# The expert mix of a decoder layer with its router logits turned round and its search laid over partitions

### What does this kernel compute?

```python
xn = layernorm(x)                               # 4096 x 512
S = softmax(xn @ router_w + router_b)           # 16 experts
G, idx = top_k(S.T, 256)                        # per expert, its 256 best tokens
out = xn[idx] @ expert_w + expert_b             # one expert_w for all experts
y = zeros.at[idx].add(G[..., None] * out)
x = x + y
```

### What does the change do?

Tokens go in groups of four tiles. The high parts of all tiles stay in SBUF (`hi`), the low parts in a ring of four groups. The logits of a group are made transposed, 12 products with the (zero-padded) router weights stationary and 512 tokens moving, then turned back by four small transposes; the softmax goes group by group. 20 of the 32 expert products run in the logits phase, lagging the tiles, and write over the high parts they have used. The other 12 run in the search, 6 matmuls a round, with the bias as a 13th product. The probabilities are transposed once, so that a partition is a pair (group, expert) and a row has 512 tokens. A round is then one compare with the count accumulated, one product with a 128 x 128 matrix `same` that sums the groups of an expert, and three VectorE operations on one column. Ranks of ties and the coefficients are made in this layout by products. The reciprocal square root is made on VectorE with a seed and four Newton steps. GpSimd only sets constants. The result is written over `x2`, and all loops are unrolled.

```diff
+            sp.dma_start(rw[:, :, :], router_w.rearrange("(c p) n -> p c n", p=P)).then_inc(s_rw, 16)
+            sp.dma_start(rb[:, :], router_b.rearrange("(e a) -> e a", a=1)).then_inc(s_b, 16)
             sp.dma_start(ew[:, :, :], expert_w.rearrange("(c p) n -> p c n", p=P)).then_inc(s_w, 16)
...
+        def z_after(n):
+            return min(EARLY, max(0, (n - 5) * EARLY // (TILES - 2)))
...
+            def logits(g):
+                pe.wait_ge(s_lo, CB * g + CB)
...
+                    for w, x in ((rwp[0], hi[:, g, c, :]), (rwp[1], hi[:, g, c, :]), (rwp[0], lo[:, g % LORING, c, :])):
+                        last = nc.tensor.matmul(LB[:, :], w[:, c, :], x, start=(k == 0), stop=(k == 3 * CB - 1))
...
+            for n in range(TILES + 3):
+                if n < TILES:
+                    transposes(n)
+                if n >= 5 and n % CB == 1:
+                    logits(n // CB - 1)
+                if n >= 6 and n % CB == 2:
+                    logit_rows(n // CB - 1)
+                for m in range(z_after(n), z_after(n + 1)):
+                    expert(m)
...
+            for r in range(BITS):
+                late_matmuls(r)
+                pe.wait_ge(s_cnt, r + 1)
+                nc.tensor.matmul(CN[:, 0:1], same[:, :], count[:, r % 2:r % 2 + 1], start=True, stop=True).then_inc(s_sum, 1)
...
+            for n in range(TILES + 3):
+                if n < TILES:
+                    split(n)
+                if n == 0:
+                    act.wait_ge(s_w, 16)
+                    nc.scalar.activation(flat(ewp[0][:, :, :]), flat(ew[:, :, :]), ACT.Copy).then_inc(s_ewhi, 1)
...
+            def z_keep(n):
+                dve.wait_ge(s_z, n + 1)
+                dve.wait_ge(s_lg, n // CB + 1)
+                nc.vector.tensor_tensor(zview(n), wide(ZB[n % 2][:, :]), wide(eb[:, :]), ALU.add).then_inc(s_ze, 1)
...
+            for r in range(BITS):
+                this, other = cand[:, r % 2:r % 2 + 1], cand[:, 1 - r % 2:2 - r % 2]
+                nc.vector.tensor_scalar(taken, pt, this.bitcast(F32), 0.0, ALU.is_ge, ALU.add,
+                                        accum_out=count[:, r % 2:r % 2 + 1]).then_inc(s_cnt, 1)
+                nc.vector.tensor_tensor(other, this, bits[:, r + 1:r + 2], ALU.bitwise_or).then_inc(s_srch, 1)
+                dve.wait_ge(s_sum, r + 1)
+                nc.vector.tensor_scalar(add[:, :], CN[:, 0:1], float(TOPK), float(1 << (BITS - 1 - r)), ALU.is_lt,
+                                        ALU.mult).then_inc(s_srch, 1)
+                dve.wait_ge(s_srch, 3 * r + 3)
+                nc.vector.tensor_tensor(other, other, add[:, :], ALU.bitwise_xor).then_inc(s_srch, 1)
+                dve.wait_ge(s_srch, 3 * r + 4)
...
+            dve.wait_ge(s_ze, EARLY)
+            dve.wait_ge(s_zl, TILES - EARLY)
+            for n in range(TILES):
+                nc.vector.scalar_tensor_tensor(wide(x2[:, n, :]), zview(n), coef[:, n // CB, n % CB:n % CB + 1], wide(x2[:, n, :]),
+                                               ALU.mult, ALU.add).then_inc(s_out, 1)
```

More of the change, by code:

```diff
@@ L1044, in sem @@
             return ctx.enter_context(nc.semaphore(name))
-        TE = TILES * E
         BITS = 30
-        PER = TE // 4
-        z = sb("z", [P, TILES, D], F32)
+        GROUPS = TILES // CB
+        EARLY = 20
+        LORING = 4
+        spot_of_hi = -(-nc.sbuf_base // 32) * 32
+        hi = sb("fhi", [P, GROUPS, CB, 512], F32R)
+        z = nc.alloc_sbuf_tensor_at("fz", [P, GROUPS, CB, 512], F32, offset=spot_of_hi)
+        lo = sb("flo", [P, LORING, CB, 512], F32R)
         ew = sb("ew", [P, CB, D], F32)
@@ L1051, in expert_mix @@
         ewp = [sb(f"ewp{i}", [P, CB, D], F32R) for i in range(2)]
+        pt, taken, equal = (ew[:, k, :] for k in range(3))
+        lt = ew[0:E, 3, :]
         rw = sb("rw", [P, CB, E], F32)
-        rwp = [sb(f"rwp{i}", [P, CB, E], F32R) for i in range(2)]
+        rwp = [sb(f"rwp{i}", [P, CB, P], F32R) for i in range(2)]
         eb = sb("eb", [P, D], F32)
-        rb = sb("rb", [P, E], F32)
-        tmp = sb("rs_tmp3", [P, 2, TILES], F32)
+        ebp = sb("ebp", [P, D], F32R)
+        pick = sb("fpick", [P, P], F32R)
@@ L1057, in expert_mix @@
+        rb = sb("rb", [E, 1], F32)
+        var = sb("var3", [P, TILES], F32)
         rstd = sb("rstd3", [P, TILES], F32)
+        half = sb("half3", [P, TILES], F32)
+        seed = sb("seed3", [P, TILES], I32)
         xn = sb("xn3", [P, 2, D], F32)
[L1059 to L1074, removed]
+        prob = sb("prob", [P, CB, GROUPS, E], F32)
@@ new lines, in expert_mix @@
+        rmax = sb("rmax", [P, CB], F32)
+        rsum = sb("frsum", [P, CB], F32)
+        rinv = sb("rinv3", [P, CB], F32)
+        eqt = sb("eqt", [P, CB, P], BF16)
+        count = sb("count", [P, 4], F32)
+        cand = sb("cand", [P, 2], I32)
+        add = sb("add", [P, 1], I32)
+        bits = sb("bits", [P, BITS + 1], I32)
+        limit = sb("limit", [P, 2], F32)
+        coef = sb("coef", [P, GROUPS, CB], F32)
+        rep = sb("rep", [E, GROUPS, E], F32)
+        same = sb("same", [P, P], F32)
@@ L1075, in expert_mix @@
+        before = sb("before", [P, P], F32)
+        group = sb("fgroup", [P, GROUPS], F32)
         TR = [pb(f"f_tr{i}") for i in range(2)]
@@ L1108, in _ @@
             sp.dma_start(eb[:, :], expert_b.rearrange("(a n) -> a n", a=1).broadcast_to([P, D])).then_inc(s_b, 16)
-            sp.dma_start(rb[:, :], router_b.rearrange("(a n) -> a n", a=1).broadcast_to([P, E])).then_inc(s_b, 16)
-            def turn(b):
+            for b in range(B):
                 sp.wait_ge(s_out, 2 * b + 2)
-                sp.dma_start(ov[bass.ds(b, 1)].rearrange("o p t d -> (o p) t d"),
-                             z[:, bass.ds(2 * b, 2), :]).then_inc(s_st, 16)
-            turns(sp, B, turn)
+                sp.dma_start(ov[b], x2[:, 2 * b:2 * b + 2, :]).then_inc(s_st, 16)
@@ L1116, in _ @@
             sp.wait_ge(s_st, 16 * B)
[L1118 to L1131, removed]
+        @block.gpsimd
@@ new lines, in _ @@
+        def _(pool):
+            for i in range(2):
+                nc.gpsimd.memset(rwp[i][:, :, :].bitcast(F32), 0.0).then_inc(s_zero, 1)
+                pool.wait_ge(s_zero, i + 1)
+            nc.gpsimd.memset(pick[:, :].bitcast(F32), 0.0).then_inc(s_zero, 1)
+            pool.wait_ge(s_zero, 3)
+            for i in range(2):
+                nc.gpsimd.memset(pick[XD * i:XD * i + 1, :].bitcast(F32), 1.0).then_inc(s_zero, 1)
+                pool.wait_ge(s_zero, i + 4)
+            nc.gpsimd.memset(group[:, :], 1.0).then_inc(s_zero, 1)
+            pool.wait_ge(s_zero, 6)
+            nc.gpsimd.affine_select(out=group[:, :], in_=group[:, :], compare_op=ALU.is_ge, fill=0.0, base=0,
+                                    pattern=[[-E, GROUPS]], channel_multiplier=1).then_inc(s_mask, 1)
+            pool.wait_ge(s_mask, 1)
+            nc.gpsimd.affine_select(out=group[:, :], in_=group[:, :], compare_op=ALU.is_ge, fill=0.0, base=E - 1,
+                                    pattern=[[E, GROUPS]], channel_multiplier=-1).then_inc(s_mask, 1)
+            pool.wait_ge(s_same, 2)
+            pool.wait_ge(s_mask, 2)
+            nc.gpsimd.affine_select(out=before[:, :], in_=same[:, :], compare_op=ALU.is_ge, fill=0.0, base=-1,
+                                    pattern=[[1, P]], channel_multiplier=-1).then_inc(s_mask, 1)
@@ L1133, in _, with transposes @@
         @block.tensor
         def _(pe):
-            pe.wait_ge(s_wlo, 2)
-            def product(out_bank, t, w):
+            def transposes(n):
+                pe.wait_ge(s_xn, n + 1)
+                if n >= 2:
+                    pe.wait_ge(s_lo, n - 1)
+                for c in range(CB):
+                    last = nc.tensor.transpose(TR[n % 2][:, c * P:(c + 1) * P], xn[:, n % 2, c * P:(c + 1) * P], ident[:, :])
+                last.then_inc(s_tr, 1)
+            def logits(g):
+                pe.wait_ge(s_lo, CB * g + CB)
+                if g == 0:
+                    pe.wait_ge(s_rwlo, 1)
+                if g:
+                    pe.wait_ge(s_lt, g)
@@ L1143, in product, with logit_rows @@
                         k += 1
[L1144 to L1150, removed]
+                last.then_inc(s_lg, 1)
+            def logit_rows(g):
+                pe.wait_ge(s_lt, g + 1)
+                for i in range(CB):
+                    t = CB * g + i
+                    last = nc.tensor.transpose(LG[:, t * E:(t + 1) * E], lt[:, i * P:(i + 1) * P], ident[0:E, 0:E])
+                last.then_inc(s_ltt, 1)
@@ L1151, in transposes, with expert_parts @@
+            def expert_parts(n):
+                g, i = spot(n)
+                parts = []
                 for c in range(CB):
-                    last = nc.tensor.transpose(TR[t][:, c * P:(c + 1) * P], xn[:, t, c * P:(c + 1) * P], ident[:, :])
-                last.then_inc(s_tr, 1)
-            def logits(n, t, more2):
```

(192 more changed lines are left out.)

162 lines of the change are left out of this document (35 added, 127 removed).

### What does the profiler show before the change?

One profiled execution on the slowest core, in us unless ns is written; L12 is line 12 of the kernel. 1 busy time (PEld: TensorE's weight loads), 2 busy tenths in 40 slices (PEclk: granted clock), 3 DMA queues, 4 the chain that ended last, 5 costly groups with the idle time before them and its releaser, 6 DMA issues. The chain is left out here.

```text
span 2913.9 us, 40038 instructions
## 1 busy us (share of the span) xinstructions
PE 2703.7 (93%) x13726; PEld 2042.1 (70%) x13726; DVE 1800.4 (62%) x3515; ACT 1032.8 (35%) x2543; POOL 948.0 (33%) x786
## 2 busy tenths in 40 slices
PE   3699999999999999999999999995999999979873
PEld 2588888888888888888888888884444444439752
DVE  7466556655655566656665666654776776633588
ACT  3222222332222322222232222222577777753321
POOL 2111111421111222211132111112578887760263
PEclk9999999999999999999999999998899999985697
DMA  8421112321221223211232113103776677610003
GB/s 313 170 78 68 58 58 96 122 73 58 73 102 58 91 69 116 73 58 58 87 130 73 58 59 114 60 30 121 183 189 193 175 186 185 186 41 0 0 0 115
DMA packets 165202, 289.98 MB, mean 100 GB/s; under 512 B 11680, under 2 KB 78240, under 8 KB 162976
## 3 DMA queue, kind: packets, MB, share of 16 engines
q1 hardware_dynamic: 165024, 287.66, 31.5%
HBM read 194.81 MB, written 92.27 MB: 99 GB/s over the span
## 5 line engine op out<-in xcount | busy, mean ns | idle before, releaser
L439 PE MATMUL pj<-xnt,whi 128*128 128x512 f32 x2048 | 704.2, 405 | 15.8 <-DMA xnt<-xt_scratch 15.8
L519 ACT ACTIVATE pr<-sc,nmx 128x128 f32<-128x128 f32 (+1 forms) x512 | 210.6, 416 | 934.3 <-DVE nmx L591 934.3
L394 POOL TENSOR_TENSOR qt<-rot,swp 128x512 f32<-128x512 f32 x128 | 166.1, 1298 | 1126.5 <-DVE swp L572 1126.5
L439 PEld LDWEIGHTS pj<-xnt,whi 128*128 128x128 f32 x2048 | 385.7, 188 | 108.0 <-DMA xnt<-xt_scratch 16.2
L990 DVE TENSOR_REDUCE xnmx<-xsc 128x1 f32<-128x512 f32 x512 | 336.7, 685 | 163.6 <-PE xsc L810 160.7
L439 PE MATMUL pj<-xnt,wlo 128*128 128x512 f32 x1024 | 398.8, 389 | 0.0
L780 POOL TENSOR_TENSOR xprt<-xprt 128x512 f32<-128x512 f32 x256 | 320.2, 1280 | 116.3 <-PE xob L830 63.2
L436 PE MATMUL pj<-whi,xnt 128*128 128x512 f32 x1024 | 351.7, 405 | 0.0
L932 ACT ACTIVATE xprt<-xst 128x512 f32<-128x512 f32 x512 | 290.7, 595 | 112.5 <-PE xst L819 109.1
L570 DVE TENSOR_TENSOR rot<-pj,trig 128x512 f32<-128x512 f32 x256 | 177.0, 691 | 226.3 <-PE pj L439 226.3
L591 DVE TENSOR_REDUCE nmx<-sc 128x1 f32<-128x128 f32 (+1 forms) x512 | 158.6, 352 | 177.4 <-PE sc L465 172.9
(11 more groups left out here) (155 smaller groups left out, 4615.6 us busy)
## 6 DMA issues: line engine op xcount, KB each, us to landing
xnt<-xt_scratch SPq DMA_DIRECT2D x64, 1024.0 KB, 8.0
x_scratch<-xio SPq DMA_DIRECT2D x64, 512.0 KB, 3.6
xio<-x_scratch SPq DMA_DIRECT2D x48, 512.0 KB, 4.1
qst<-sq_scratch SPq DMA_DIRECT2D x96, 256.0 KB, 5.0
kst<-sk_scratch SPq DMA_DIRECT2D x96, 256.0 KB, 5.7
xt_scratch<-parts SPq DMA_DIRECT2D x16, 1024.0 KB, 4.7
sq_scratch<-qp SPq DMA_DIRECT2D x32, 512.0 KB, 8.0
sk_scratch<-kp SPq DMA_DIRECT2D x32, 512.0 KB, 4.7
```

The lines of the kernel that those rows point to most:

```text
L394: nc.gpsimd.tensor_tensor(qk["QK".index(kind)][h][:, :, :].rearrange("p b n -> p (b n)"), rot[r % 2][:, :], swp[r % 2][:, :], ALU.add).the ...
L439: last = nc.tensor.matmul(bank[:, :], wpart[:, w, i * HD:(i + 1) * HD], moving, start=(k == 0), stop=(k == 3 * CB - 1))
L519: nc.scalar.activation(pr[:, a % 4, lo:hi], SC[a % 2][:, lo:hi], ACT.Exp, bias=nmx[:, a % 4, t:t + 1], accum_out=rsum[:, a % 4, t:t + 1]). ...
```

### What were the times without the change?

| | |
|---|---|
| time, median of 3 runs | 2922.05 us (2916.3 to 2922.57) |
| profiled execution: its time, its span | 2915.57 us, 2913.9 us |
| PE busy, of the span | 2703.7 us (93%) |
| DVE busy | 1800.4 us (62%) |
| ACT busy | 1032.8 us (35%) |
| POOL busy | 948.0 us (33%) |

### What happened to the run time?

Run time went down by 3.5%.

The kernel after takes 2818.41 us (median of 4 runs, 2815.54 to 2820.72) against 2919.97 us before, a ratio of 0.9653 with a 95% interval of 0.9642 to 0.9665: 101.6 us or 3.5% less. The profiled execution's span is 2813.8 us against 2913.9, so 100.1 us less. The expert mix, counted from its first load, is 298.9 us of that before and 198.1 after.

A forecast was written before the change was run, and what follows sets the result against it. The prediction took TensorE at clock 0.50 to bound the logits phase and VectorE, slowed beside GpSimd, the search. Savings 7 + 3 + 8 + 60 + 5 = 83 us, taken as 76, gave 2846 us, range 2826 to 2878.

The forecast's parts named there:

- A new round of 1.8 to 2.2 us, thirty of them 62 us: Search: one compare 0.69 us, a count product about 0.5, two tiny operations about 0.2 each, plus hand-overs; 60 us less.
- 60 us saved in the search: Search: thirty shorter rounds, about 62 us in all, replace a VectorE-bound window of 122 us holding 29 rounds.
- 7 us taken off the sum of 83 for stalls that the rows didn't show: Whole expert mix: gain taken as 76 us instead of 83, for unseen stalls in in-order queues and unrolled code.
- The dense stream lifts the clock, and the phase with 20 expert tiles takes some 100 us, 6 to 8 less: Logits phase: logits fall from 75 to 22 us, experts add 54, transposes cost 31 or about half at full clock.
- 3 us at the start by loading the router first and dropping waits: Start of the expert mix: loading the router first and dropping waits saves about 3 us.
- 8 us by the softmax in groups: Ahead of the search: softmax done by groups saves about 8 us.
- 5 us in the tail: Behind the search: the tail loses about 5 us, while the 32 closing operations stay.
- Six expert products fit beside a round: Search: six expert products, 1.4 us, fit beside each round of 1.8 to 2.2 us.
- The rival that TensorE stays at 0.50, 2962 us: Logits phase takes 185 us, 77 more; 3.5 us rounds save only 21, the rest 16; given little chance (slower: 0.03).

### Why was the prediction right and where it was wrong?

The forecast was 2846 us, 76 less than the kernel before, with a range of 2826 to 2878; measured were 2818.41, 101.6 less. The direction and the main mechanism (a shorter search round, and a full clock in the logits phase) held. The size did not: the time lies 8 us below the range.

**Main cause of the outcome.** The search went from 4.26 to 1.63 us a round, and its 29 rounds behind the first gave 78.3 of the 100.1 us between the two traces. Three things make up the 2.63 us a round, taken away one after the other: with GpSimd's work alone taken out of the old kernel the round was 3.06 us (1.20 less, and the time 37.5 us less); with eight of the twelve expert products gone as well it was 2.39 us (0.67 less, 63.1 us less in all); the new layout, a row of 512 tokens for each (group, expert) with the count accumulated by the compare, makes it 1.63 (0.76 less). The order matters: with the products cut and GpSimd left in, the round fell by only 0.30 us, since VectorE's waits for GpSimd covered TensorE's queue and the clock fell to 0.50 besides.

**A new round of 1.8 to 2.2 us, thirty of them 62 us: mis-sized, and this is the step that failed.** The prediction summed compare (0.69), count product (0.5) and two small operations (0.2 each) to 1.6 us and laid hand-overs between the engines on top; its 62 us are 2.07 us a round, so 0.48 for them. The round measured 1.62 us from compare to compare: 0.75 for the compare, 0.48 from its end to the first small operation (the count product with the hand-overs on both sides), twice 0.16 for the small operations and 0.07 behind them. The hand-overs were all but contained in the 0.5 already set for the count product. Thirty rounds are 49 us, 13 less than forecast.

**60 us saved in the search: 78.3 measured.** Beside those 13 us, the prediction set 30 new rounds against a window of the old trace that holds about 29 old ones (1.6 us), and that window of 122 us began some 4 us into them: they took 125.5 us. That makes the 18.3.

**7 us taken off the sum of 83 for stalls that the rows didn't show: none came.** TensorE was busy 88.45 of 89.40 us in the logits phase and 41.85 of 42.00 us in the first 26 rounds of the search. These 7 and the 18.3 are the 25 us by which the forecast fell short, as the smaller terms nearly cancel.

**The dense stream lifts the clock, and the phase with 20 expert tiles takes some 100 us, 6 to 8 less: the result is right, the reason is too coarse.** The phase ran at clock 1.00 from about 2637 us on. From its transposes behind the wait for the weights to its last product it takes 99.0 us (2629.7 to 2728.7), against 107.6 before (2627.6 to 2735.2). But a dense stream was not enough. With the turned logits alone undone TensorE was busy for 143.56 of 144 us, and yet the clock averaged 0.77 and the kernel took 35 us more; and the old phase was as dense, busy for 106.67 of its 108 us, at a granted clock of 0.50. What differed was what the stream held: the old one 12 products with 16 columns a tile beside the transposes, the new one 12 products with 512 columns for every four tiles, and expert products with 512. The page "TensorE: Matmul & The Clock Gate" of the Trainium skill says (What's actually happening) that the array's clock is either at 1.2 or at 2.4 GHz and that activity releases the throttle. The two levels are seen here as 0.50 and 1.00. By the second half of that sentence the old phase should have had the full clock too, and it had not; there the measurement decides.

**3 us at the start by loading the router first and dropping waits: did not come.** TensorE's stream of transposes began 2.1 us later than before, of which 0.7 us lie ahead of the expert mix. VectorE makes the low part of the expert weights (2.29 us) ahead of the tiles in both kernels.

**8 us by the softmax in groups: right, if the first round is counted in.** From the last product of the phase to the first compare it was 4.6 us less, and the first round was 4.4 us shorter; in the old kernel it had waited for an expert tile at the lower clock (5.49 us). Start, phase and softmax together were to give 18 us and gave 15.6 up to the second round: a sum right within 3 us, in part because the phase and the first round made up for the start.

**5 us in the tail: right.** 6.0 us, with the closing operations unchanged.

**Six expert products fit beside a round: right, and better than free.** With the same products dealt twelve to a round and none to the last 17, the kernel took 20.2 us more: full rounds took 2.97 us, empty ones no less than 1.62. With two products in each round instead of six, and eight tiles more in the logits phase, it took 27.0 us more; in its trace the eight tiles took 20.4 us and the slower rounds 5.2.

**The rival that TensorE stays at 0.50, 2962 us:** its condition didn't come. The stretch at 0.50 within the logits phase ended near 2637 us.

### What carries over to other kernels?

An engine off the critical path can still be the largest cost on it: look at the minimum, median and maximum of one small operation, and where the median is many times the minimum, see what runs beside it. Cut a serial round by asking which chain is next once the first is shortened; here three were stacked (the round fell from 4.26 to 3.06, 2.39 and 1.63 us), and cutting the second alone gave 0.3 us a round, part of it eaten by a lower clock. Independent TensorE work beside a latency chain is to be spread evenly, as much in each step as the chain hides: here six products a round were 20 us better than twelve in some rounds and none in the others. Where a phase gains by the full clock, read the granted clock before and after turning short products (16 columns) into long ones (512): here that was worth 35 us, the fewer products and the clock together.

### What did the runs show of the hardware that wasn't expected?

- Expert products that hide behind the chain also quicken it. With six 512-column products a round the granted clock stayed at 1.00 and VectorE waited 0.40 us for the count product; with two or none the clock fell to 0.50, the count product took 0.60 us, and the round 1.82 instead of 1.62.
- TensorE without an idle gap ran at 0.50 where its stream was products with 16 columns and transposes (106.67 of 108 us busy). With expert tiles between runs of 48 such products it changed between 0.50 and 1.00 in every group.
- A VectorE operation on 16 columns with two inputs in SBUF took 1218 ns in the median beside GpSimd's operations of 1.3 us, ended when the GpSimd operation ended, and took 176 ns without them: the price was set by the length of the other engine's operation and not by its own.
